# Repacked eight-head attention, per-pair value products, and re-shared work between ScalarE and VectorE in a transformer tower

**Trace summary.** The page is one execution under the profiler, slowest core; times in us unless marked ns, Lnnn a source line. Parts: engine busy times, 40 slices in busy tenths (PEclk is TensorE's granted clock), DMA queues, the critical chain, the costliest instruction groups (busy, mean ns, idle before and its releaser), DMA issues.

```text
span 712.0 us, 9310 instructions; the slowest of 8 cores (705.7 to 712.0 us)
## 1 busy us (share of the span) xinstructions
PE 563.1 (79%) x3455; PEld 431.4 (61%) x3455; DVE 481.1 (68%) x872; ACT 286.3 (40%) x581; POOL 119.9 (17%) x144
## 2 busy tenths in 40 slices
PE   2336579517998799899766688998899999988996
PEld 2213368313476799855555434996457845678995
DVE  1187793426858999756799975124588546589995
ACT  0342772542047365248455411112223331563651
POOL 0000000002420000034366612000244205100000
PEclk9756679958999999999865589999889989998999
DMA  8992799799500344500000000377000000004200
GB/s 224 313 337 106 236 334 343 253 322 332 221 1 2 118 148 142 215 0 1 0 1 0 1 0 0 107 260 256 1 1 2 1 1 1 1 1 156 78 1 15
DMA packets 9391, 80.64 MB, mean 113 GB/s; under 512 B 1281, under 2 KB 1826, under 8 KB 2466
## 3 DMA queue, kind: packets, MB, share of 16 engines
q1 hardware_dynamic: 9346, 80.04, 33.2%
HBM read 79.80 MB, written 0.23 MB: 112 GB/s over the span
## 4 chain that ended last, share of the span: by engine, by line
PE 37%; DVE 34%; issue 11%; ACT 6%; DMA 5%; POOL 4%; SPq 1%; DVEq 1%; ACTq 1%; PEldq 0%; POOLq 0%; PEld 0%
DMA slot<-in_wte 5%; PE bank L298 5%; PE bank L930 4%; DVE arena L2348 4%; PE bank L1606 4%; DVE wide L1707 4%; DVE arena L2366 3%; PE bank L1572 3%; DVE split_mem L1709 3%; DVE split_mem L1530 3%; ACT slot L455 2%; DVE split_mem L1537 2%; DVE split_mem L1708 2%; PE bank L1840 2%; POOL arena L583 2%
## 5 line engine op out<-in xcount | busy, mean ns | idle before, releaser
L298 PE MATMUL bank<-resident 128*128 128x512 bf16 (+1 forms) x405 | 110.5, 410 | 40.2 <-DVE arena L2366 19.9
L298 PEld LDWEIGHTS bank<-resident 128*128 128x128 bf16 x405 | 38.8, 104 | 93.4 <-issue 19.0
L1606 PE MATMUL bank<-split_mem 128*128 128x304 f32 x480 | 78.3, 314 | 13.6 <-DVE split_mem L1537 11.0
L1606 PEld LDWEIGHTS bank<-split_mem 128*128 128x128 f32 x480 | 72.3, 198 | 16.2 <-DVE split_mem L1537 12.8
L1572 PE MATMUL bank<-split_mem 128*128 128x304 f32 x480 | 76.7, 308 | 1.0 <-ACT wide L1644 1.0
L1572 PEld LDWEIGHTS bank<-split_mem 128*128 128x128 f32 x480 | 70.7, 193 | 2.2 <-ACT wide L1644 1.5
L455 ACT ACTIVATE slot<-slot 128x896 f32<-128x896 f32 x48 | 45.0, 938 | 21.8 <-DMA slot<-in_wte 20.2
L476 DVE TENSOR_REDUCE wte_parts<-slot 128x3 f32<-128x2688 f32 x11 | 32.4, 2951 | 16.4 <-DMA slot<-in_wte 16.2
L1709 DVE TENSOR_TENSOR split_mem<-wide,split_mem 128x608 fp32r<-128x608 f32 x48 | 38.0, 793 | 1.7
L1707 DVE TENSOR_TENSOR wide<-wide,bank 128x608 f32<-128x608 f32 x48 | 37.5, 780 | 0.4 <-PE bank L1594 0.4
L2088 POOL TENSOR_TENSOR arena<-arena 128x608 f32<-128x608 f32 x24 | 33.0, 1375 | 26.1 <-DVE arena L2366 26.1
(11 more groups left out here) (361 smaller groups left out, 1174.3 us busy)
## 6 DMA issues: line engine op xcount, KB each, us to landing
slot<-in_wte SPq DMA_DIRECT2D x27, 1344.0 KB, 13.7
slot<-in_experts SPq DMA_DIRECT2D x24, 1344.0 KB, 6.5
late<-in_late SPq DMA_DIRECT2D x1, 3168.0 KB, 29.8
late<-in_wo SPq DMA_DIRECT2D x1, 1728.0 KB, 21.9
slot<-in_wte SPq DMA_DIRECT2D x3, 448.0 KB, 13.5
rest<-in_rest SPq DMA_DIRECT2D x1, 1281.0 KB, 16.7
arena<-in_patches SPq DMA_DIRECT2D x1, 912.0 KB
arena<-in_w_emb SPq DMA_DIRECT2D x1, 576.0 KB
```

The costliest lines, as they stand in the source:

```text
L298: nc.tensor.matmul(bank[:, b, first:], constants[:, 0:P], constants[:, first:], start=True, stop=True)
L1606: last = nc.tensor.matmul(bank[:, y, 0:TOKENS], r32(w2[:, f, own:own + P]), r32(x), start=(e == 0 and f == 0 and i in (0, 3)), stop=(e == ...
```

**Timings so far.**

| stretch, us | what | PE busy | DVE busy | ACT busy | POOL busy | granted clock | DMA share | GB/s |
|---|---|---|---|---|---|---|---|---|
| 6 to 31 | patches, first norm | 9.59 | 4.22 | 5.30 | 0 | 0.91 | 0.99 | 295 |
| 31 to 60 | layer 0 | 12.20 | 19.41 | 13.41 | 0 | 0.56 | 0.95 | 323 |
| 60 to 98 | layer 0 | 21.52 | 33.16 | 24.40 | 0 | 0.68 | 0.59 | 190 |
| 98 to 131 | layer 0 | 31.28 | 13.96 | 10.55 | 0 | 0.90 | 1.00 | 347 |
| 131 to 160 | rest of the table | 5.90 | 11.70 | 16.27 | 0 | 0.64 | 0.82 | 266 |
| 218 to 307 | experts of layer 1 | 80.95 | 78.55 | 44.58 | 1.90 | 0.96 | 0.35 | 125 |
| 495 to 568 | attention of layer 3 | 69.08 | 52.19 | 22.77 | 27.21 | 0.93 | 0.05 | 18 |
| 618 to 712 | experts of layer 3 | 80.92 | 81.32 | 46.11 | 0 | 0.95 | 0.14 | 48 |

**Reference program.**

```
# layer 0 attention subtracts a term that needs the sum over all 50257 rows of a table
#   L0_attn_wte (50257 x 192, float32), which is read from memory in full
# layers 1 and 3, feed-forward: 8 dense experts of 768 hidden features
he = gelu(t @ w1[e].T + b1[e]); out += cw[:, e:e+1] * (he @ w2[e].T + b2[e])
# layer 3 attention, 8 heads of 24 features, each cut into three parts of 8
q3,q4,q5 = parts(q); k3,k4,k5 = parts(k); v3,v4,v5 = parts(v)
x3 = attn(q4, cat(k3, k4), cat(v3, v4))     # over 2 x 38 keys
x4 = attn(q5, cat(k3, k5), cat(v3, v5))
x5 = attn(q5, cat(k4, k5), cat(v4, v5))
out = cat(x3, x4, x5) @ w_proj.T + b_proj
```

**Change tried.** It has five parts. (1) 20 unused products run on TensorE before the patch products. (2) The load of `wo0` is issued after table block 1 and not after block 0; VectorE takes 12 table blocks and ScalarE 15 where it was 11 and 16, and ScalarE's pieces are placed elsewhere in layer 0. (3) The weights of layer 3's queries and keys are laid out so that four products of 128 rows replace five of 64, and two key parts lie on rows 0 to 63 and 64 to 127. (4) The products with the values are made once for a pair of images, after all three query parts have been turned, with 10 products for an image where it was 18; most of them take the probabilities of two query parts (76 columns) for one load of values. The unused products of that loop go from 5 of 256 columns before most units to 5 of 512 columns for a pair. (5) ScalarE rounds two of an expert's three hidden pairs, and VectorE orders its other work around that.

```diff
-WTE_ON_DVE = (4, 6, 8, 10, 14, 15, 16, 18, 21, 23, 25)
-WTE_DVE_OPEN, WTE_DVE_PAIRS, WTE_DVE_ATTENTION = 1, 4, 8
+ROUNDED_BY_ACT = 2
+WTE_ON_DVE = (4, 8, 10, 12, 14, 15, 17, 18, 20, 22, 24, 26)
+WTE_DVE_OPEN, WTE_DVE_PAIRS, WTE_DVE_ATTENTION = 1, 4, 10
+PATCH_WARMED = 20
...
         def patch_pe(pe):
+            zeros = staged[:, 0:2 * P].bitcast(BF16)
+            pe.wait_ge(cnt("zeroed").sem, cnt("zeroed").done(0))
+            for _ in range(PATCH_WARMED):
+                nc.tensor.matmul(bank[:, BANKS - 1, :], zeros[:, 0:P], zeros, start=True, stop=True)
...
-                if n == 0:
+                if n == 1:
                     sp.dma_start(layer0.wo.rearrange("p n e -> p (n e)"), t_in["wo0"]).then_inc(load_wo, 16)
...
                     value(u, 0)
+                    table.take(3)
                     exp(u + 1, 1)
...
                             take(u + p - 1, p - 1, g)
+                        if p == 2:
                             table.take(1)
                         if p + 1 < PAIRS:
                             value(u + p + 1, (p + 1) % 2)
-                            table.take(2)
-                    table.take(2)
+                            table.take(1)
+                    table.take(9)
                     output(g, 0)
...
-                table.take(3)
+                table.take(6)
                 open_(0)
-                table.take(1)
+                table.take(2)
...
             ln_act(act, 0, turn=False)
-            table.take(3)
...
-                self.qk = c(KF, 5, GPAD)
+                self.qk = c(P, 4, GPAD)
-                self.kbd = [c(KF, 2, 3, NH3, SEQ) for _ in range(2)]
+                self.kbd = [c(P, 2, 2, NH3, SEQ) for _ in range(2)]
-                self.pt = [c(G3, 2, 3, P) for _ in range(2)]
+                self.pt = [c(G3, 6, 3, P) for _ in range(2)]
...
-                        for half, part in enumerate(HALVES[j]):
-                            last = nc.tensor.matmul(bank[img * SLOT:(img + 1) * SLOT, 2 * b + half, 0:NH3 * SEQ], self.qk[:, QUERY[j], at:at + SLOT],
-                                                    self.kbd[p % 2][:, img, part].rearrange("p h t -> p (h t)"), start=True, stop=True)
+                        for half, keys in enumerate(KEYS_OF[j]):
+                            own = slice(half * KF, (half + 1) * KF)
+                            last = nc.tensor.matmul(bank[img * SLOT:(img + 1) * SLOT, 2 * b + half, 0:NH3 * SEQ], self.qk[own, QUERY[j], at:at + SLOT],
+                                                    self.kbd[p % 2][own, img, keys].rearrange("p h t -> p (h t)"), start=True, stop=True)
...
+                def mix(u, p):
+                    pe.wait_ge(p_in.sem, p_in.done(3 * (u + p) + 2))
+                    pe.wait_ge(v_in.sem, v_in.done(u + p))
+                    pe.wait_ge(o_taken.sem, o_taken.done(u + p - 1))
+                    sums = bank[0:KF, 7, 0:6 * SEQ].rearrange("p (j i t) -> p j i t", j=3, i=2)
                     for img in range(2):
+                        probs_of, values_of, own = self.pt[p % 2], self.vw[p % 2][:, img], slice(img * SLOT, img * SLOT + SEQ)
+                        add = lambda ways, slots, part, gr, start=False, stop=False: nc.tensor.matmul(
+                            sums[:, ways, img], values_of[:, part, gr, :], probs_of[:, slots, gr, own], start=start, stop=stop)
+                        for gr in range(3):
+                            add(slice(0, 2), slice(0, 3, 2), 0, gr, start=(img == 0 and gr == 0))
+                        add(slice(0, 1), slice(1, 2), 1, 0)
+                        add(slice(2, 3), slice(4, 5), 1, 0)
+                        for gr in range(1, 3):
+                            add(slice(0, 3, 2), slice(1, 5, 3), 1, gr)
+                        for gr in range(3):
+                            last = add(slice(1, 3), slice(3, 6, 2), 2, gr, stop=(img == 1 and gr == 2))
                     last.then_inc(mixed.sem, 1)
...
-                    for n in range(5):
+                    for n in range(4):
...
-                        if n > 1 and j != 1:
-                            warm(WARMED["L3"][3], 7, 256)
                         turn(3 * u + n, n % 2)
                         if n + 3 < units:
                             scores(u, n + 3)
-                        if n:
-                            mix_unit(u, n - 1)
+                        if j == 0 and p:
+                            mix(u, p - 1)
                         if j == 0 and p + 1 < PAIRS:
+                            pe.wait_ge(v_in.sem, v_in.done(u + p))
+                            warm(WARMED["L3"][3], 6)
                             values(u + p + 1, p + 1)
-                    mix_unit(u, units - 1)
+                    mix(u, PAIRS - 1)
...
+            def round_act(self, act, e, j):
+                part = slice(2 * j, 2 * j + 2)
+                act.wait_ge(self.hid_gated.sem, self.hid_gated.done(ROUNDED_BY_ACT * e + j))
+                nc.scalar.activation(self.hid_high[e % 2][:, part].bitcast(F32R), self.hid[e % 2][:, part], ACT.Copy).then_inc(self.hid_rounded.sem, 1)
...
+                        if e and f % 2 and f // 2 < ROUNDED_BY_ACT:
+                            self.round_act(act, e - 1, f // 2)
...
                 self.w2_act(act, EXPERTS - 1)
+                for j in range(ROUNDED_BY_ACT):
+                    self.round_act(act, EXPERTS - 1, j)
...
-                        ch.do(V.tensor_tensor(self.hid[b][:, part], self.hid[b][:, part], gate, ALU.mult))
-                        ch.do(V.tensor_copy(self.hid_high[b][:, part].bitcast(F32R), self.hid[b][:, part]))
+                        product = V.tensor_tensor(self.hid[b][:, part], self.hid[b][:, part], gate, ALU.mult)
+                        if j < ROUNDED_BY_ACT:
+                            product.then_inc(self.hid_gated.sem, 1)
+                            if j == 0:
+                                self.w1_dve(dve, e + 2)
+                            if j == 1 and e:
+                                self.w2_dve(dve, e)
+                            dve.wait_ge(self.hid_rounded.sem, self.hid_rounded.done(ROUNDED_BY_ACT * e + j))
+                        else:
+                            ch.do(product)
+                            ch.do(V.tensor_copy(self.hid_high[b][:, part].bitcast(F32R), self.hid[b][:, part]))
```

More of the change, by code:

```diff
@@ L120 @@
 KBD_BASE = {"L1": PAIRS - 1, "L3": 2 * PAIRS - 2, "L3f": 3 * PAIRS - 3}
-PJ_BASE = {"L1": 0, "L3": 8, "L3f": 13}
+PJ_BASE = {"L1": 0, "L3": 8, "L3f": 12}
 HALVES = [(0, 1), (0, 2), (1, 2)]
 QUERY = [0, 1, 1]
-PJ_BANK = [0, 1, 2, 3, 6]
+PJ_BANK = [0, 1, 2, 3]
+KEYS_OF = [(0, 0), (0, 1), (1, 1)]
 TURNING = [False, True, True, True, True, True, True, True, False, True, True]
@@ L235, in build @@
                   "wo_sum wo_taken h_sum h_ready gates_in gates_turned gates_copied gate_spread second_sum acc_in back_sum "
-                  "final h1_sum h1_in y1_sum wte_ended wte_third wte_total wo_total wo_spread wo_half_in off_sum x_halves w1_high w1_low w2_high w2_low hid_split rank_in d_ready dg_ready xd_sum xd_in turned_d d_in y_in done_sum "
+                  "final zeroed h1_sum h1_in y1_sum wte_ended wte_third wte_total wo_total wo_spread wo_half_in off_sum x_halves w1_high w1_low w2_high w2_low hid_split hid_gated hid_rounded rank_in d_ready dg_ready xd_sum xd_in turned_d d_in y_in done_sum "
                   "logit_sum logit_in logit_turned routed exp_in exp_out choice_sum keep_turned mixed quant "
@@ L392, in patch_dve @@
             ch.step(nc.vector.memset(rows_b[0:1, :], 0.0))
-            for x in (logits_T, mean_var, h, kept, staged):
+            nc.vector.memset(staged[:, :], 0.0).then_inc(cnt("zeroed").sem, 1)
+            for x in (logits_T, mean_var, h, kept):
                 ch.step(nc.vector.memset(x[:, :], 0.0))
@@ L1148, in spread_keys @@
             def spread_keys(self, ops, p, img):
-                at, shape = (2 * p + img) * SEQ, [KF, 3, NH3, SEQ]
-                return ops.tensor_tensor(self.kbd[p % 2][:, img], self.qk[:, 2:5, at:at + SEQ].unsqueeze(2).broadcast_to(shape),
+                at, shape = (2 * p + img) * SEQ, [P, 2, NH3, SEQ]
+                return ops.tensor_tensor(self.kbd[p % 2][:, img], self.qk[:, 2:4, at:at + SEQ].unsqueeze(2).broadcast_to(shape),
                                          const("hmask8").unsqueeze(1).unsqueeze(3).broadcast_to(shape), ALU.mult)
@@ L1222, in values @@
                                                     self.copies[:, m, 2 * p + img].rearrange("p c t -> p (c t)"),
-                                                    self.w[:, m, 5 * KF:8 * KF], start=(m == 0), stop=(m == KT - 1))
+                                                    self.w[:, m, 4 * P:4 * P + 3 * KF], start=(m == 0), stop=(m == KT - 1))
                     last.then_inc(v_sum.sem, 1)
@@ L1234, in turn @@
                     last.then_inc(turned.sem, 1)
[L1237 to L1241, removed]
-                    for img in range(2):
```

(31 more changed lines are left out.)

**After the run.** Run time went down by 2.6%.

The kernel after the change takes 697.16 us (median of 4 runs, 695.43 to 698.07), the one before 715.07 us on the same chip; the ratio is 0.9737, with a 95% interval of 0.9699 to 0.9775. The predicted time was 692 us in a range of 683 to 703. Disturbed executions, in which one die's cores show a lower granted clock, are left out of every ratio: one of the kernel before (746.92 us), one with the table's blocks as before (730.57 us) and two of the four with the values put ahead (701.9 and 708.59 us).

A forecast was written before the change was run, and what follows sets the result against it. The table's loads bound the kernel up to 157 us, VectorE the experts and the period of layer 3's attention. From 715 us it took off 10 (table), 10 (experts) and 3 (attention), giving 692 us, range 683 to 703.

The forecast's parts named there:

- The table's end: End of the table's loads, up to 157 us: 10 us off some 15 us lost from 60 to 98 us and 5 us after 131 us.
- some 5 us to the load of `wo0` behind block 1: Table's loads: with `wo0` (1,728 KB at about 330 GB/s) behind block 1, that block gains some 5 us.
- better placed pieces: Table's loads: with more pieces taken early and right after the attention, the loads should pause less.
- The experts: Two expert stages, VectorE the limit: 16 of 24 roundings of 477 ns leave it; 5 us from each stage, 10 us.
- TensorE's idle time in the first stretch: Experts: TensorE idles 6.9 us before its second products, 5.7 for VectorE's weight rests; this caps the gain, taken at 5 us.
- the room the prediction gave it: Experts: ScalarE has room for the roundings, being busy for 44.6 us of 89.
- Layer 3's attention: Layer 3's attention: 3 us gained from its opening and its end; most of what the value products save is off the path.
- the reading that VectorE sets the period: Layer 3's attention: GpSimd waits 32.2 us for VectorE's sums, so VectorE sets the period.
- a fifth of the projections and a third of the first spreading of the keys: Opening of layer 3's attention: loses a fifth of 5.3 us of projections and a third of the first key spreading.
- Its gain at the end of the attention: End of layer 3's attention: it loses one unit's products, part of the 3 us.
- a fall of TensorE's clock: Layer 3's attention: without products between units the clock falls, adding 25 us or so; 720 us if the table's end gains nothing.

**Why the prediction was right on the sum and wrong on the attention.**

**The main cause.** The change took 18 us off (715.07 to 697.16 us) because VectorE no longer limits the dense experts and the loads of the table pause less for lack of free buffers. With the roundings alone put back on VectorE the kernel took 710.25 us, 13.1 us more than with the whole change (697.16 us). With the table's blocks alone shared and placed as before it took 706.98 us, 9.8 us more, and the table ended as late as in the kernel before (155.2 us against 155.3). Against these stand 2.4 us that layer 3's attention lost. There, the new layout of queries and keys, with two halves of the scores on different rows of TensorE, saved 9.5 us, and taking the value products by pair cost 11.9 us: with the products by query part and all else kept the kernel took 683.0 us.

**The table's end, forecast 10 us earlier: it came 9.6 us earlier.** The size was right, but the terms inside were of another kind than told. The prediction gave some 5 us to the load of `wo0` behind block 1 and the rest to better placed pieces, as if they added up. Moving the load with the old pieces brought the table's end to 155.2 us, no gain, though block 1 was summed 8 us sooner on the slowest core (from 22.00 us, not 30.09): the loads paused as before (the DMA engines busy for 0.61 of the time from 60 to 98 us, 0.59 before), and the last block was still issued at 142 us behind 18 pieces of ScalarE in a row. The pieces alone brought it to 149.8 us, and only with them the load order was worth 4.1 us more. These ends of the table are uncertain by some 2 us, as kernels with the same work up to there ended it at 143.5 to 145.7 us. The earlier load counted here only once the buffers behind it came free sooner. The 20 unused products ahead of the patches have no run of their own, and the two runs on the table keep them; on the median core the patch products started 3.2 us later and the last began 0.9 us later (14.5 to 22.0 us, before 11.3 to 21.1), which shows no gain at that point.

**The experts, forecast 10 us: they gave 11.5 us in the traces and 13.1 us by the run.** The mechanism was right: VectorE set 9.12 us for an expert, and afterwards TensorE's products follow each other without a gap, 8.46 us for an expert. The term was sized from TensorE's idle time in the first stretch, 6.9 us, and taken at 5; it measured 7.2 us there and 4.3 us in layer 3. ScalarE had the room the prediction gave it: a rounding costs it 706 ns for VectorE's 478 ns, and its roundings are a small part of the chain in that stretch, where TensorE's first products have 37.6% of the chain and its second 37.0%.

**Layer 3's attention, forecast 3 us faster: it was 2.4 us slower.** The step that failed is the reading that VectorE sets the period because GpSimd waits for its sums, so that work taken off TensorE is mostly off the path. In the window of one pair of images in the kernel before, TensorE is busy for 13.00 of 13.00 us (1.4 us of them with unused products) and VectorE for 10.31. GpSimd did wait for VectorE, but VectorE waited in turn for scores (6.6 us in all). The cheaper scores (1.25 to 0.74 us for a group of eight at full clock) brought a pair from 13.0 to 11.9 us with VectorE's work in it as before (21 operations in each window), so VectorE alone did not set the 13.0 us.

The other gain of the new layout lies ahead of the first normalisation, 19.7 to 14.5 us. The forecast had some 2 us there, a fifth of the projections and a third of the first spreading of the keys, and that much came: on the slowest cores the first scores began 9.75 us after the first projection before, and 7.65 us after. The other 3.1 us lie between the first scores and the first normalisation (10.0 to 6.9 us), where two groups of scores took 2.30 us each at half clock before and none does there after. The forecast had nothing for them. Its gain at the end of the attention was a loss: from the last normalisation to the output projection it took 6.3 us before and 9.1 us after.

That the attention came within 6 us of its forecast is luck: a gain of 9.5 us and a loss of 11.9 us, neither of them in the forecast, nearly cancel, and the experts' surplus of 1.5 us makes up for a part of the rest. So the whole time fell into its range in part by luck.

That the two halves stand on different rows is what changed for these instructions. The Trainium skill's page TensorEngine Tiling (Array Packing), under Key Properties, says that tiles operate independently and that different tiles "can execute LdWeights and Matmul in parallel". By that rule the two halves should overlap, and the trace agrees: eight of these instructions take 0.74 us in a burst where they took 1.25 us, both at a granted clock of 1.00.

The value products by pair then lost more than this. Their count fell to 160 from 288, but they came as one block of 40 that VectorE's next values had to wait for, and TensorE fell idle between blocks, for 4.3 of the 16.45 us of a pair. The granted clock over a pair fell from 1.00 to 0.80, and a block took 4.96 us at half clock and 2.79 us at full clock. With five unused products before two of three turns put back, and nothing else changed, the kernel took 688.04 us and this stretch 119.2 us in place of 124.7. With a third buffer and the next values ahead of the block the stretch took 121.0 us. So the clock and the order each carry a part; how they add was not tried. The end of the attention goes with the clock: from the last normalisation to the output projection it is 9.1 us after the change, and 6.3 us with the unused products back, as with the products by query part and as before. What the unused products do not give back lies between the first and the last normalisation: 48.5 us after the change, 45.9 us with them, 39.9 us with the products by query part.

The prediction named a fall of TensorE's clock as the way to a slower kernel, at 720 us. That fall did come, in part of this one stretch, and cost about 5.5 us rather than 25: the granted clock was 0.50 to 0.71 in the stretches with the blocks of 532 and 547 us and mostly 1.00 elsewhere. The Trainium skill's page TensorE: Matmul & The Clock Gate, in Part 1, says that "the default state is throttled, and activity releases the throttle". The trace agrees in direction: the block at 547.38 us runs at the lower level, 1.2 GHz, after TensorE was busy for 1.62 us of the 4 us from 542 to 546, and the one at 555.88 us at the upper, 2.4 GHz, some microseconds after TensorE had been busy for 6.00 us of the 6 us from 546 to 552.

**What to carry to other kernels.**

Before a stretch is put down to the engine that others wait for, take a window of exactly one period, and count in it the operations that come once per step: an engine that is busy for all of it is the first suspect, and a wait in the chain of another engine can be two steps away from it. Then take some work off that engine alone and see if the period follows, as it did here (13.0 to 11.9 us). Fewer and larger instructions are no gain where they gather work into a block that stands in front of what another engine needs, or leave TensorE idle long enough to lose its clock. And an earlier load can be worth nothing as long as the buffers behind it come free at the old times, so loads and the freeing of buffers are best changed and measured together.

**What the runs showed that was not expected.**

- Two sets of 64-row float32 products on different halves of the rows cost TensorE about six tenths at the same clock: 0.74 us for eight instructions of 304 columns, in place of 1.25 us. All 96 took 8.9 us in place of 17.1 us, as 16 of them had run at half clock before.
- Putting 35 unused products of 256 columns back into a loop that already had idle time made the kernel faster, by 9.1 us (697.16 to 688.04 us). The stretch around them gave 5.5 us of it, and the experts of layer 3 after it took 76.2 us in place of 78.1. The rest lies ahead of the edit, at the table's end (143.8 us for 145.7), and is no effect of it.
- Two changes to the table's loads that gave 0 us and 5.5 us one at a time gave 9.6 us together, with some 2 us of uncertainty in each.
